# Attention in a fused layer: sums of probabilities gathered at block ends into the maxima's PSUM banks, with 160 instead of 136 additions on GpSimd

**Trace summary.** One profiled execution on the slowest core, in us unless ns is written; L12 is line 12 of the kernel. 1 busy time (PEld: TensorE's weight loads), 2 busy tenths in 40 slices (PEclk: granted clock), 3 DMA queues, 4 the chain that ended last, 5 costly groups with the idle time before them and its releaser, 6 DMA issues. The chain is left out here.

```text
span 2558.5 us, 39425 instructions
## 1 busy us (share of the span) xinstructions
PE 2469.5 (97%) x13218; PEld 1726.4 (67%) x13218; DVE 1725.5 (67%) x3757; ACT 1437.7 (56%) x2764; POOL 1651.2 (65%) x1699
## 2 busy tenths in 40 slices
PE   8989999999999999997989999998999997999998
PEld 6865555555555555553767888887888886788886
DVE  3338887878787878761886565668565564777776
ACT  3214566666666666664775565567556563454553
POOL 4403868686868777676975766765666766455554
PEclk9978999999999999998989999999999998999999
DMA  7861121212121211101966454567454447574553
GB/s 249 273 190 37 35 62 37 61 40 61 37 65 34 67 46 52 47 22 50 332 236 179 140 166 135 159 200 205 135 165 138 155 152 247 181 231 132 144 154 102
DMA packets 232666, 329.59 MB, mean 129 GB/s; under 512 B 56560, under 2 KB 102672, under 8 KB 228240
## 3 DMA queue, kind: packets, MB, share of 16 engines
q1 hardware_dynamic: 195856, 283.47, 36.3%
q0 software_dynamic: 35968, 43.06, 5.8%
q10 hardware_dynamic: 640, 0.55, 0.1%
HBM read 180.63 MB, written 112.22 MB: 114 GB/s over the span
## 5 line engine op out<-in xcount | busy, mean ns | idle before, releaser
L846 ACT ACTIVATE p_probs<-p_ps_s 128x512 f32<-128x512 f32 (+3 forms) x1280 | 598.0, 540 | 340.6 <-PE p_ps_s L779 331.1
L1424 POOL DMA_DIRECT2D p_eT<-p_ex x1024 | 539.9, 536 | 268.8 <-DVE p_ex L1690 216.9
L877 DVE TENSOR_REDUCE p_parts<-p_ps_m 128x1 f32<-128x512 f32 x768 | 472.4, 682 | 92.8 <-PE p_ps_m L766 92.5
L731 POOL TENSOR_TENSOR p_added<-p_added,p_probs 128x2048 f32<-128x2048 f32 x112 | 513.6, 4586 | 20.6 <-ACT p_probs L846 8.4
L766 PE MATMUL p_ps_m<-k_m,q 96*128 96x512 f32 (+3 forms) x1280 | 476.6, 403 | 7.6 <-PEq L1965 3.5
L779 PE MATMUL p_ps_s<-q,k_e 98*128 98x512 f32 (+3 forms) x1280 | 451.1, 382 | 2.3 <-ACT p_probs L846 2.2
L766 PEld LDWEIGHTS p_ps_m<-k_m,q 96*128 96x128 f32 x1280 | 242.6, 192 | 181.5 <-DVE p_parts L877 89.8
L779 PEld LDWEIGHTS p_ps_s<-q,k_e 98*128 98x128 f32 x1280 | 238.3, 191 | 136.3 <-issue 57.7
L881 DVE CUSTOM_DVE_ANT_0 p_masked<-p_ps_m,p_mask 128x384 f32<-128x384 f32 (+3 forms) x512 | 223.8, 487 | 105.0 <-PE p_ps_m L766 98.1
L798 PE MATMUL p_ps_c<-p_probs,v_e 128*32 128x512 f32 (+3 forms) x2560 | 288.3, 541 | 4.7 <-POOL p_probs L716 4.6
L1824 POOL TENSOR_TENSOR p_acc<-p_acc,logit 128x512 f32<-128x512 f32 x112 | 162.4, 1450 | 152.5 <-ACT logit L1877 149.3
(11 more groups left out here) (190 smaller groups left out, 4791.3 us busy)
## 6 DMA issues: line engine op xcount, KB each, us to landing
logits_t<-logit SPq DMA_DIRECT2D x32, 1024.0 KB, 5.0
p_eT<-p_ex POOLq DMA_DIRECT2D x1024, 32.0 KB, 2.1
logit<-logits_t SPq DMA_DIRECT2D x128, 256.0 KB, 3.5
q<-q_t SPq DMA_DIRECT2D x96, 256.0 KB, 4.6
c_first<-L_ffn_W_dram SPq DMA_DIRECT2D x64, 256.0 KB, 5.7
p_x<-L_attn_x_dram SPq DMA_DIRECT2D x32, 256.0 KB, 5.4
q_t<-p_f_hi SPq DMA_DIRECT2D x32, 256.0 KB, 6.0
q_t<-p_f_lo SPq DMA_DIRECT2D x32, 256.0 KB, 6.1
```

What stands on the lines that cost most here:

```text
L731: pool.tensor_tensor(a[:, :, :], first[:, :, :], probs[s % RING][:, :, :], ALU.add).then_inc(s_add, 1)
L846: act.activation(probs[s % RING][:, h, q0:BLK], ps_s[:, u % ST_BANKS, q0:BLK], ACT.Exp).then_inc(s_exp, 1)
L877: dve.tensor_reduce(to, bank, AX.X, ALU.max).then_inc(s_taken, 1)
L1424: pool.dma_start(eT[r][p * QD:(p + 1) * QD, i, :, :], ex[i * QD:(i + 1) * QD, 2 * r:2 * r + 2, bass.ts(p, P)]).then_inc(s_eT[r], 16)
```

**Timings so far.**

- median of 3 runs: 2562.74 us (2562.68 to 2563.24)
- profiled execution: its own time, its span: 2560.52 us, 2558.5 us
- TensorE (PE) busy: 2469.5 us, 97%
- weight loads (PEld), VectorE (DVE), GpSimd (POOL), ScalarE (ACT) busy: 67%, 67%, 65%, 56%
- `p_added` additions on GpSimd, 136 in all: 513.6 + 110.2 us, mean 4586 and 4593 ns
- context products, 2560 records: 288.3 us busy, 4.7 us idle before them
- maxima, 768 plain reductions on VectorE: 472.4 us, 682 ns each
- exponentials, 1280: 598.0 us, 540 ns each

**Computes.**

```python
def _L0_attn_ref(x, Wq, Wk, Wv, Wo, bo):
    ...
    q = (x @ Wq).reshape(b, n, NUM_KV_GROUPS, GROUP_SIZE, HEAD_DIM)      # b 2, n 2048, 4 groups of 4 heads of 32
    k = (x @ Wk).reshape(b, n, NUM_KV_GROUPS, HEAD_DIM)
    v = (x @ Wv).reshape(b, n, NUM_KV_GROUPS, HEAD_DIM)
    scores = jnp.einsum('bqgsd,bkgd->bgsqk', q, k) * scale
    causal = jnp.arange(n)[:, None] < jnp.arange(n)[None, :]
    scores = jnp.where(causal, -jnp.inf, scores)
    attn = jax.nn.softmax(scores, axis=-1)
    ctx = jnp.einsum('bgsqk,bkgd->bqgsd', attn, v)
    return ctx.reshape(b, n, D_OUT) @ Wo + bo
...
x = _layernorm(x + _L0_attn_ref(x, ...), axis=-1)
x = _layernorm(x + _L0_ffn_ref(x, ...), axis=-1)     # soft mixture of 16 experts
```

**Change tried.** The steps in ADDED grow from 17 to 20 per iteration (136 to 160 additions over the program, as the first step of a block needs none of its own). The bank ps_d goes; the maxima get it as their fourth. The steps that are still summed by TensorE directly (`late`: the four on the diagonal, and step 9 of the longest blocks) are summed together after the block's last context product, into a bank taken in turn from the maxima's; the sum of the added tiles goes into another such bank, and VectorE transposes both, adds them and takes the inverse. The ring of probability buffers has 11 places instead of 8; two other buffers are shared or cut to make room. The scheduling model follows suit: GpSimd's work is ordered by readiness, and the lead for scores is 150 ns instead of 300. PAIRS is empty, so the transfers named "move" are never issued.

```diff
-RING = 8
-ST_BANKS, M_BANKS = 3, 3
+RING = 11
+ST_BANKS, M_BANKS = 3, 4
...
-ADDED = [[], [0, 1, 2, 3], [0, 1, 2, 3, 4, 5, 7], [0, 1, 3, 4, 5, 6, 8, 9, 11]]
+ADDED = [[], [0, 1, 2, 3], [0, 1, 2, 3, 4, 5, 6, 7], [0, 1, 2, 3, 4, 5, 6, 7, 8, 10, 11]]
+PAIRS = [{}, {}, {}, {}]
...
+def late(n):
+    return [s for s in range(FIRST[n], END[n]) if not is_added(s) and not is_moved(s)]
...
     def context(self, s):                      # in Clock
-        self.packed_products(self.context_ready(s), BLK - first_query(s), 1 if is_added(s) else 2)
+        self.packed_products(self.context_ready(s), BLK - first_query(s), 1)
...
+    def sums(self, what, n):
+        self.packed_products(self.sums_ready(what, n), sums_columns(what, n), 1)
...
-def plan(fed=1500, lead=300, longest=1700, idle=50, press=0, near=0):
+def plan(fed=1500, lead=150, longest=1700, idle=50, press=0, near=0):
...
             k.context(c)
             c += 1
-            n, qb = STEPS[c - 1][0], BLOCKS[STEPS[c - 1][0]][1]
-            if c == END[n] and ADDS[qb]:
-                owed = n
+            if c == END[STEPS[c - 1][0]]:
+                n = STEPS[c - 1][0]
+                owed.append(("late", n))
+                if ADDS[BLOCKS[n][1]]:
+                    owed.append(("sums", n))
...
+def bank_slots():
+    slots, flips, out = [(what, a) for what, a, _ in order() if what in ("maximum", "late", "sums")], 0, {}
+    left = []
+    for v, (what, a) in enumerate(slots):
+        out[what, a] = (v % M_BANKS, left[v - M_BANKS] if v >= M_BANKS else ("nobody", 0))
+        flips += what != "maximum"
+        left.append(("maximum", a + 1) if what == "maximum" else ("flip", flips))
+    return out
...
-        masked = [al.sbuf(f"p2_masked{r}", [P, BLK]) for r in range(4)]
+        masked = [al.sbuf(f"p2_masked{r}", [P, BLK]) for r in range(3)]
...
-        sums_t = al.sbuf("p2_sums_t", [P, BLK])
+        sums_t = al.sbuf("p2_sums_t", [P, 2, BLK])
+        total = al.sbuf("p2_total", [P, 16])
...
-        mu_sq = al.sbuf("p2_mu_sq", [P, E * S])
...
+        mu_sq = w_raw.rearrange("p g c -> p (g c)")
...
-        ps_d = al.psum("p2_ps_d", 1)
...
             def context(s):                    # TensorE
                     if n > 0:
                         pe.wait_ge(s_take, n)
-                        pe.wait_ge(s_dt, n)
...
-                if not is_added(s):
+                mm.then_inc(s_ctx, 1)
+
+            def late_sums(n):
+                at = bank("late", n)
+                tiles = late(n)
+                for s in tiles:
+                    q0 = first_query(s)
                     for h in range(HPG):
                         part = slice(h * HD, (h + 1) * HD)
-                        mm = pe.matmul(ps_d[part, 0, q0:BLK], ones[:, :], probs[s % RING][:, h, q0:BLK],
-                                       start=s == first_direct(n), stop=last and not ADDS[qb])
-                mm.then_inc(s_ctx, 1)
+                        mm = pe.matmul(ps_m[part, at, q0:BLK], ones[:, :], probs[s % RING][:, h, q0:BLK],
+                                       start=s == tiles[0], stop=s == tiles[-1])
+                mm.then_inc(s_late, 1)
...
             def block_sums(n):
+                at = bank("sums", n)
+                pe.wait_ge(s_add, adds_to(FIRST[n] + ADDED[BLOCKS[n][1]][-1]))
+                for h in range(HPG):
+                    part = slice(h * HD, (h + 1) * HD)
+                    mm = pe.matmul(ps_m[part, at, :], ones[:, :], added[n % 2][:, h, :], start=True, stop=True)
+                mm.then_inc(s_sum, 1)
...
                     act.wait_ge(s_ctx, s - RING + 1)      # ScalarE, exp
                     if is_added(s - RING):
                         act.wait_ge(s_add, adds_to(s - RING))
+                    elif is_moved(s - RING):
+                        act.wait_ge(*landed(place("move")[s - RING]))
+                    else:
+                        act.wait_ge(s_late, STEPS[s - RING][0] + 1)
...
+            def flip_late(n):                  # VectorE
+                dve.wait_ge(s_late, n + 1)
+                dve.transpose(sums_t[:, 0, :], ps_m[:, bank_slots()["late", n][0], :]).then_inc(s_flip, 1)
+
+            def flip_sums(n):
+                dve.wait_ge(s_sum, SUMS_TO[n])
+                dve.transpose(sums_t[:, 1, :], ps_m[:, bank_slots()["sums", n][0], :]).then_inc(s_flip, 1)
+
             def inverse(n):
+                dve.wait_ge(s_flip, n + 1 + SUMS_TO[n])
+                columns = sums_t[:, :, :].rearrange("p k (b r) -> p b r k", r=32)[:, :, 0, :]
                 if ADDS[BLOCKS[n][1]]:
...
+                    dve.tensor_reduce(total[:, :], columns, AX.X, ALU.add).then_inc(s_tot, 1)
+                    dve.wait_ge(s_tot, SUMS_TO[n])
+                    dve.reciprocal(inv_t[:, :], total[:, :]).then_inc(s_rc, 1)
```

More of the change, by code:

```diff
@@ L356 @@
 M_LEAD = 80
-ADDED = [[], [0, 1, 2, 3], [0, 1, 2, 3, 4, 5, 7], [0, 1, 3, 4, 5, 6, 8, 9, 11]]
+MOVING = 4
+ADDED = [[], [0, 1, 2, 3], [0, 1, 2, 3, 4, 5, 6, 7], [0, 1, 2, 3, 4, 5, 6, 7, 8, 10, 11]]
+PAIRS = [{}, {}, {}, {}]
 ADDS = [max(len(a) - 1, 0) for a in ADDED]
-ADDS_TO = [sum(ADDS[qb] for _, qb in BLOCKS[:n + 1]) for n in range(NBK)]
 SUMS_TO = [sum(ADDS[qb] > 0 for _, qb in BLOCKS[:n + 1]) for n in range(NBK)]
@@ L389, in is_added, with is_moved, partner, moved_onto @@
     return kt in ADDED[BLOCKS[n][1]]
-def first_direct(n):
-    return min(s for s in range(FIRST[n], END[n]) if not is_added(s))
-def adds_to(s):
+def is_moved(s):
     n, kt = STEPS[s]
-    qb = BLOCKS[n][1]
-    return ADDS_TO[n] - ADDS[qb] + max(ADDED[qb].index(kt), 1)
+    return kt in PAIRS[BLOCKS[n][1]]
+def partner(s):
+    n, kt = STEPS[s]
+    return FIRST[n] + PAIRS[BLOCKS[n][1]][kt]
+def moved_onto(s):
+    n, kt = STEPS[s]
+    return kt in PAIRS[BLOCKS[n][1]].values()
+def late(n):
+    return [s for s in range(FIRST[n], END[n]) if not is_added(s) and not is_moved(s)]
 def unit_width(u):
@@ L416, in __init__ @@
     def __init__(self):
-        self.pe = self.act = self.dve = self.pool = 0.0
+        self.pe = self.act = self.dve = self.pool = self.dma = 0.0
         self.packed, self.again, self.run = False, False, 0.0
         self.maxed, self.scored, self.expd, self.chosen, self.summed = {}, {}, {}, {}, {}
-        self.rows, self.taken, self.flipped, self.done = {}, {}, {}, {}
+        self.rows, self.taken, self.flipped, self.done, self.freed = {}, {}, {}, {}, []
+        self.landed, self.added, self.used, self.added_up = {}, {}, {}, {}
+        self.jobs = []
         self.work, self.moves = [], []
-        self.groups, self.stall = 0, {"m": 0, "s": 0, "c": 0}
+        self.groups, self.stall = 0, {"m": 0, "s": 0, "c": 0, "r": 0}
     def matmul(self, ready, columns):
@@ L440, in packed_products, with bank_free @@
         self.packed = True
+    def bank_free(self):
+        return self.freed[-M_BANKS] + self.HOP if len(self.freed) >= M_BANKS else 0
     def maximum_ready(self, u):
@@ L445, in maximum_ready, with ring_free @@
             return INF
-        return max(self.maxed[u - M_BANKS] + self.HOP if u >= M_BANKS else 0,
-                   self.scored[4 * END[n - QB] - 1] + 6000 if n >= QB else 0)
+        return max(self.bank_free(), self.scored[4 * END[n - QB] - 1] + 6000 if n >= QB else 0)
+    def ring_free(self, s):
+        s -= RING
+        if s < 0:
+            return 0
+        if s not in self.done:
+            return INF
+        n = STEPS[s][0]
+        if is_moved(s):
+            return max(self.done[s], self.landed.get(s, INF))
+        if is_added(s):
+            return max(self.done[s], self.added.get(s, INF))
+        return self.used.get(n, INF)
     def scores_ready(self, s, h):
         n, u = STEPS[s][0], 4 * s + h
-        if n not in self.rows or (s >= RING and s - RING not in self.done):
+        if n not in self.rows or self.ring_free(s) == INF:
             return INF
@@ L456, in context_ready @@
         n = STEPS[s][0]
-        if 4 * s + 3 not in self.expd or (s == FIRST[n] and n > 0 and n - 1 not in self.flipped):
+        if 4 * s + 3 not in self.expd or on_diagonal(s) and s not in self.chosen:
             return INF
         return self.HOP + max(self.chosen[s] if on_diagonal(s) else self.expd[4 * s + 3],
-                              max(self.taken[n - 1], self.flipped[n - 1]) if s == FIRST[n] and n > 0 else 0)
+                              self.taken[n - 1] if s == FIRST[n] and n > 0 else 0)
     def maximum(self, u):
@@ L477, in maximum, with run_jobs @@
             self.moves.append((self.maxed[u], "maxima keys", (it + 1, c)))
+    def run_jobs(self, until):
+        while self.jobs:
+            best = None
+            for j, (ready, kind, s) in enumerate(self.jobs):
+                r = ready()
+                if r < INF and (best is None or r < best[0]):
+                    best = (r, j)
+            if best is None or max(best[0], self.pool) > until:
+                return
+            r, j = best
+            _, kind, s = self.jobs.pop(j)
```

(168 more changed lines are left out.)

26 lines of the change are left out of this document (10 added, 16 removed).

**After the run.** New time over old: 0.9867, so faster.

The kernel after the change takes 2529.24 us (median of 4 runs, 2525.33 to 2530.12), before it 2562.71 us (2562.0 to 2563.24): 33.5 us less, a ratio of 0.9867 with a 95% interval of 0.985 to 0.9884. The profiled execution took 2529.19 us with a span of 2527.5 us, against 2558.5 us before.

What follows compares the result with a forecast made beforehand. The prediction took TensorE's work to bound the middle of attention. It summed 2562.7 - 21 (products by ones) - 6 (fewer switches) + 6 (the end) = 2542 us, 8 times in 10 between 2529 and 2557.

Steps and rivals of the forecast that it cites:

- TensorE is busy 149.50 of 150 us, so what leaves it counts in full.: Mid-attention, TensorE sets the pace; work leaving it counts in full unless another engine takes its place.
- 24 products by ones off TensorE, 21 us.: In attention, 24 four-head products by ones, 0.89 us each, move to GpSimd additions: 21 us off TensorE.
- Fewer switches between packed and other products, thanks to grouping at block ends, 6 us.: Sums gathered at block ends let context products go two by two; fewer returns to unpacked matmuls save some 6 us.
- The end, 6 us lost.: In attention's last block, two more additions cost about 9 us and reordering returns some 3 us: 6 us lost.
- GpSimd at 88% and VectorE under 82%, both still under TensorE.: In attention, 24 additions raise GpSimd from 77% to about 88%; VectorE, with 24 more transposes, stays under 82%.
- the deeper ring: Eleven probability buffers let the longest blocks run ahead of GpSimd; no size of its own given.
- The way to slower: Late additions stop TensorE at block sums, 1.5 us for each of 24, no grouping gain: 2584 us; slower chance 0.09.

**Why the prediction was too cautious.**

It said 2542 us, between 2529 and 2557. Measured were 2529.24 us, and the ratio of 0.9867 to 2562.7 us makes 2528.6 us, at the lower edge of that range. The direction was right; the gain was 33.5 us and not 21. Its steps one by one:

- **"TensorE is busy 149.50 of 150 us, so what leaves it counts in full."** Here it failed: it took the busy share for work, and so it had no term for the time that the maxima's fourth bank gives back. The kernel before had TensorE waiting inside that busy time, as its products for maxima were held up by VectorE, which had not yet given a bank back. The weight loads of these products show 78.5 us of idle time ended by VectorE between 300 and 1050 us, and 13.4 us after the change. One product for a maximum took 239 ns, start to next start, and takes 222 ns; over attention that is the 18.9 us that the sum didn't have.
- **24 products by ones off TensorE, 21 us.** As a size it was about right: with everything else of the change in place, going from 136 to 160 additions shortened the work ahead of the last block by 21.6 us, though 13 fewer switches to packed products (219 instead of 232) are in that figure. But it doesn't hold by itself. With the additions alone, on three banks and eight buffers, the kernel took 2569.82 us, 7.1 us more than before, since 18.0 us came back as longer distances of maxima and scores.
- **Fewer switches between packed and other products, thanks to grouping at block ends, 6 us.** The forecast priced one return to other products at 0.08 us (0.97 less 0.89) and gave no number of them; at that price 6 us are 75 switches. There are 20 fewer groups (219 instead of 239). With 66 groups more the kernel took 13.5 us longer, 0.20 us for each, so an estimate for the 20 is 4 us. The source was another than forecast: the additions alone bring the groups down to 221, the rest of the change with 136 additions only to 232. Packed products as a whole took 24.2 us less up to the last maximum, where the two terms together said 27.
- **The end, 6 us lost.** The wait was the right one, the size too small: 8.7 us. The last additions end 69.2 us after the last maximum instead of 55.3, 14.0 us later where the forecast had 9; the diagonal products no longer come after them, which gives back 6.3 us where the forecast had 3; and the last sum, after 10.45 us in which TensorE is idle, runs at half the clock, which with the step to the next stage costs 1.0 us more.
- **GpSimd at 88% and VectorE under 82%, both still under TensorE.** They are 91% and 83.5% (682.26 and 626.20 of 750 us). With eight buffers instead of eleven the kernel took 2557.98 us, 28.7 us more. The prediction named the deeper ring as a condition and gave it no price.
- **The way to slower**, an addition later than planned that stops TensorE at the block's sum: not seen between 300 and 1050 us. The loads of the block's sums are idle for only 6.6 us in all, 5.8 us of it ended by VectorE (4.0 + 1.8) and none to speak of by GpSimd.

That the forecast came within 13 us is partly luck: the terms that it had add up to 14.8 us less as measured (24.2 less 0.7 and 8.7), not 21, and the 18.9 us of the maxima that it lacked more than made up for it.

The main cause of the measured outcome is the fourth bank for the maxima, on top of which the additions pay. It can be counted in the traces, one of each kernel. Between 300 and 1050 us, these are the loads of maxima that VectorE held for more than 150 ns, and the mean distance from one 512-column product for a maximum to the next record:

| kernel | banks for maxima | held loads | distance, ns |
|---|---|---|---|
| before | 3 | 218 | 272 |
| before, with the 160 additions alone | 3 | 281 | 279 |
| after, with a bank of their own for the sums | 3 | 260 | 276 |
| after | 4 | 53 | 253 |
| after, with 136 additions | 4 | 69 | 252 |
| after, with eight buffers | 4 | 84 | 255 |
| after, with shorter packed groups | 4 | 97 | 252 |

Whatever else differs, three banks give 272 to 279 ns and four give 252 to 255. In the kernel before, a held product of 512 columns took 326 ns and one not held 248; with 161 fewer of them held (47 instead of 208), an estimate of the direct gain is 13 us in these 750 us.

As whole kernels: with all of the change but that bank (sums in a bank of their own, three for the maxima) the kernel took 2579.31 us, 50.1 us more than with it and 16.6 us more than before, and its loads of maxima waited 96.9 us for VectorE. The lead for scores differed there too; in the kernel with four banks it made no difference (2529.63 us). With the bank and the ring but only 136 additions, the kernel already took 2542.6 us, 20.1 us of the 33.5. The other 13.4 us are the additions. The eleven buffers are needed as well: with eight and all 160 additions only 4.7 us of the gain are left, and the maxima's 512-column products stay at 255 ns, so that this loss is not the banks'.

The Trainium skill, Perfetto Trace Analysis, section Matmul Optimizations, advises seeing to it that all eight PSUM banks are in use; the Trainium skill's section Matmuls on the same page wants independent matmuls to rotate through banks, so that one is emptied while the next is filled. Here both kernels use all eight (3 + 3 + 1 + 1 and 3 + 4 + 1). In this case the second rule is borne out: with the maxima going round four banks instead of three, 53 of their loads were held by VectorE instead of 218. And it matters who holds the eight: a bank kept for sums that stand ready once per block was worth more as a fourth one for the maxima.

What stays open: the fourth bank alone could not be given to the kernel before, as it comes from gathering the sums at the block's end, and three banks with the gathering and the old list of additions weren't run. The 50 us are a difference between two plans, each made for its number of banks, and not 50 us of one wait; the 23 ns more for each 512-column product for a maximum (276 against 253) are an estimate of 16 us of it in the 750 us looked at, and the clock of 9 us (an estimate, below); the rest is not traced to a cause. Nor was the ring of eight run with 136 additions, so it is not shown whether the bank alone needs the eleven buffers, nor whether they serve GpSimd's lag or the sums held back to the block's end.

**What to carry to other kernels.**

A TensorE that shows 99.7% busy can still be waiting: look at what ended the idle time of its weight loads, and at the distance from one start to the next for one form of product, and compare forms (229 ns for scores, 239 ns for maxima pointed to it). Take the two together: in the kernel with shorter packed groups the loads of maxima were idle for 59.3 us until VectorE was done, and yet a 512-column product for a maximum took 252 ns as in the kernel after, because a load can wait while the product ahead of it still runs. Where several engines are near their limits, work taken from one is a gain only if the banks and buffers between them let the others be reached earlier: price the parts of such a change together, and ask of each bank how long it is idle. In a last block, where one engine's tail stands alone, give that engine less than elsewhere: here the 24 additions more cost 7.3 us at the end.

**What the runs showed that had not been expected.**

- The granted clock dips in the middle of attention in two kernels, though TensorE shows 98.6% busy or more: to 0.97 to 0.99 in three stretches of 150 us with three banks and the sums in their own (149.10 to 149.49 us busy), and to 0.99 in three with eight buffers (147.96 to 148.96 us busy). The kernels before and after show 1.00 (2.4 GHz) in all five stretches between 300 and 1050 us, and so does the one with the additions alone, which has the most held loads (281); so held loads do not by themselves bring the dip. Taken as lost time, (0.01 + 0.02 + 0.03) · 150 us is an estimate of 9 us for the run with three banks.
- After 10.45 us of idle time TensorE did attention's last sum at a granted clock of 0.50 (1.2 GHz), in 1.93 us instead of 1.03.
- The additions on GpSimd don't slow down with its load: 4586 and 4587 ns each at 136 and 160 of them.
